# Graph attention with two adjacency products on one core: a mask matmul of twice the width, a reordered front, and a first product that begins with three blocks

**Trace summary.** How to read it: one execution, slowest core, us unless ns; L and a number is a source line. 1 busy time by engine, 2 the same in 40 slices (tenths; PEclk the granted TensorE clock), 3 DMA queues, 4 the chain that set the end, 5 groups by cost and what they waited for, 6 DMA issues and landing times.

```text
span 790.2 us, 30184 instructions
## 1 busy us (share of the span) xinstructions
PE 758.2 (96%) x14102; PEld 559.6 (71%) x14102; DVE 552.5 (70%) x808; ACT 449.0 (57%) x361; POOL 83.4 (11%) x142
## 2 busy tenths in 40 slices
PE   7899589999999999999999999999899999999997
PEld 3345289999999999999999999444344444444443
DVE  3066999999999999999999971599842222254333
ACT  0497895889888898888898860355421111000000
POOL 3044730000000000000000000233300000010111
PEclk9999879999999999999999999999999999999999
DMA  7896211111111112111111010121100000011111
GB/s 288 357 359 214 107 40 53 48 46 45 57 57 44 32 43 57 57 44 41 35 57 57 5 70 5 53 68 57 37 0 1 1 0 1 1 54 40 41 38 43
DMA packets 21755, 52.41 MB, mean 66 GB/s; under 512 B 2368, under 2 KB 3904, under 8 KB 19456
## 3 DMA queue, kind: packets, MB, share of 16 engines
q1 hardware_dynamic: 20928, 49.32, 18.1%
q10 hardware_dynamic: 704, 1.18, 0.4%
HBM read 44.34 MB, written 4.33 MB: 62 GB/s over the span
## 4 chain that ended last, share of the span: by engine, by line
PE 81%; DVE 7%; issue 5%; POOL 5%; DMA 1%; ACT 1%; SPq 0%; ACTq 0%; POOLq 0%; DVEq 0%
PE pb L1095 27%; PE pb L1030 17%; PE pb L1047 16%; PE pb L1045 16%; PE pb L892 2%; PE pb L1065 2%; DVE seq L818 1%; DVE stats L793 1%; DVE rows L805 1%; DVE rows L789 1%; DVE rows L803 1%; POOL vals L327 1%; POOL Wt L320 1%; DMA seq<-in_x_turned 1%; POOL Wt L325 1%
## 5 line engine op out<-in xcount | busy, mean ns | idle before, releaser
L380 ACT ACTIVATE big<-rows,negb 128x2048 int8<-128x2048 f32 x174 | 331.3, 1990 | 0.0
L1047 PE MATMUL pb<-vals,big 128*128 128x66 f16 x4096 | 256.3, 193 | 0.0
L1045 PE MATMUL pb<-vals,big 128*128 128x66 f16 x4096 | 256.2, 192 | 0.0
L1045 PEld LDWEIGHTS pb<-vals,big 128*128 128x128 fp8e4 x4096 | 253.7, 97 | 0.0
L1047 PEld LDWEIGHTS pb<-vals,big 128*128 128x128 fp8e5 x4096 | 253.5, 96 | 0.0
L579 DVE TENSOR_TENSOR big<-big,adjT 128x512 uint32<-128x512 uint32 x240 | 151.6, 682 | 0.8 <-ACT big L380 0.8
L1030 PE MATMUL pb<-vals,adjT 128*128 128x66 f16 x4096 | 134.2, 196 | 0.1
L1030 PEld LDWEIGHTS pb<-vals,adjT 128*128 128x128 fp8e4 x4096 | 132.3, 99 | 0.3 <-issue 0.2
L1095 PE MATMUL pb<-big,S 128*128 128x512 f16 x512 | 112.6, 383 | 2.6 <-ACT big L484 2.6
L1095 PE MATMUL pb<-big,adjT 128*128 128x512 f16 x512 | 110.7, 379 | 0.0
L574 DVE TENSOR_SCALAR big<-rows,negb 128x2048 uint8<-128x2048 f32 x82 | 104.8, 1282 | 0.0
(11 more groups left out here) (111 smaller groups left out, 542.3 us busy)
## 6 DMA issues: line engine op xcount, KB each, us to landing
big<-in_adj_turned SPq DMA_DIRECT2D x16, 1024.0 KB, 7.7
rows<-a_rows SPq DMA_DIRECT2D x60, 256.0 KB, 3.2
vals<-in_x SPq DMA_DIRECT2D x16, 256.0 KB, 2.5
out<-vals SPq DMA_DIRECT2D x16, 256.0 KB, 2.0
seq<-in_x_turned SPq DMA_DIRECT2D x3, 1024.0 KB, 12.3
rows<-in_L_gnn_W_seq SPq DMA_DIRECT2D x4, 256.0 KB, 4.3
rows<-a_rows ACTq DMA_DIRECT2D x4, 256.0 KB, 3.7
S<-adjT SPq DMA_DIRECT2D x1, 1024.0 KB, 5.3
```

The source lines that it names most:

```text
L380: act.activation(masks[:, slot, t, :].bitcast(i8), rows[:, 1 - slot, :], ACT.Sign, bias=negb[:, t, bass.ds(h, 1)], scale=-1.0).then_inc(ac ...
L1045: pe.matmul(bank[:, i * IW:i * IW + VC], mask.bitcast(fp8), vals[:, k, jb, 0:VC], start=False, stop=False, skip_group_check=True)
L1047: last = pe.matmul(bank[:, i * IW:i * IW + VC], mask.bitcast(fp8w), vals[:, k, jb, VC:GC], start=False, stop=(jb == NB - 1), skip_group_ch ...
```

**Old kernel.**

| what | us |
|---|---|
| time before, median of 3 runs (787.03 to 790.53) | 789.82 |
| the profiled execution's own time | 792.02 |
| its span in the profile | 790.2 |
| TensorE matmul busy | 758.2 (96%) |
| VectorE busy | 552.5 (70%) |
| ScalarE busy | 449.0 (57%) |

**Task.**

```python
# x (2048, 512), adj (2048, 2048), 0 or 1 with a share of 1 in 256; all float32
# layer 0: graph attention, H = 16 heads of DH = 32
seq = (x @ W_seq).reshape(N, H, DH)
score1 = jnp.einsum('nhd,d->hn', seq, a1)
score2 = jnp.einsum('nhd,d->hn', seq, a2)
scores = leaky_relu(score1[:, :, None] + score2[:, None, :], 0.2)
scores = scores + (1.0 - adj)[None] * -65500.0
attn = softmax(scores, axis=-1)
hidden = jnp.einsum('hij,jhd->ihd', attn, seq).reshape(N, 512)
x = layernorm(x + elu(hidden @ W_out + b_out))
# layer 1: S = (adj + adj.T) / 2 + I, scaled on both sides by deg ** -0.5
x = layernorm(x + (adj @ (dinv[:, None] * S * dinv[None, :])) @ x)
```

**Patch.**

- Heads: for three of the four row blocks of a PSUM bank, the two mask matmuls of 66 columns become one of 132 columns, mask read as fp8e4 alone. The fourth keeps the two matmuls (a bank has no room for four of the wide ones). The adjacency matmuls read and write two pieces of 33 columns. The sign moves from the values to the adjacency, so VectorE's step that wrote negated values goes; a step that adds the low sums of the wide blocks comes. ScalarE reads two low parts per head where it read one, and compares with a steep Relu, not Sign. In head 1's mask ScalarE compares 14 blocks, in head 0's 7 (it was 11 and 9).
- Front: the first four parts of x are issued by ScalarE's queue. Seven small matmuls run before the first projection. Seven blocks of x are projected before their banks are used again. The column sums and the matmuls for the fill stand ahead of the second half of the last projection. The first head's values of the last four blocks are made by VectorE, not GpSimd, and VectorE fills all four parts of the adjacency before it cuts the first one.
- Product 1 starts with three blocks in step, where there were two; each step waits for one block of z.

```diff
-IW = CH // IPB
+IW = GC
+WIDE = IPB - 1
 NACT = 11
 NDVE = NB - NACT
-NACT0 = 9
+NACT0 = 7
 NDVE0 = NB - NACT0
+NACT1 = 14
+NDVE1 = NB - NACT1
...
-ONE8 = 8.0
-ADJ1 = 2.0 ** -6
-S_SCALE = 2.0 ** -5
-QCUTS = [0, 4, 8, 12, 15, NB]
+MASK8 = 8.0
+ADJ8 = 136.0
+ADJ1 = -2.0 ** -6
+S_SCALE = -2.0 ** -5
+STEEP = 2.0 ** 40
+QCUTS = [0, 4, 8, 12]
 Q = len(QCUTS) - 1
 EARLY = KB - 1
-FIRST = 6
-SEQ_BANK = [0, 1, 3, 4, 5, 6] + [b % 2 for b in range(FIRST, NB)]
+FIRST = 7
+WARM = 7
+SEQ_BANK = [0, 1, 3, 4, 5, 6, 2] + [b % 2 for b in range(FIRST, NB)]
...
+        def wide_low(k):
+            return bass.AP(psum, (NG * k) * CH + VC, [[8 * CH, P], [CH, NG], [IW, WIDE], [1, VC]])
+
+        def last_low(k):
+            return psum[:, NG * k:NG * (k + 1), WIDE * IW + VC:WIDE * IW + VC + C]
+
+        def by_bank(t):
+            return t.rearrange("p (g i) c -> p g i c", g=NG)
...
+        def load_x(engine, q):
+            b0, b1 = XCUTS[q], XCUTS[q + 1]
+            engine.dma_start(xT[:, b0:b1, :, :].rearrange("p b k i -> p b (k i)"), x_turned[:, b0:b1, :])\
+                  .then_inc(x_in[q], 16)
...
-            load_x(0)
             for k in range(KB):
                 sp.dma_start(W[:, k, :], w_seq[k * P:(k + 1) * P, :]).then_inc(w_in[k], 16)
             sp.dma_start(a12[:, 0, :], a1.rearrange("(o d) -> o d", o=1).broadcast_to((P, DH))).then_inc(a12_in, 16)
             sp.dma_start(a12[:, 1, :], a2.rearrange("(o d) -> o d", o=1).broadcast_to((P, DH))).then_inc(a12_in, 16)
-            for q in range(1, len(XCUTS) - 1):
-                load_x(q)
+            for q in range(4, len(XCUTS) - 1):
+                load_x(sp, q)
...
-                pool.wait_ge(built, n)
-                pool.tensor_scalar(dst[:, :, GC:GC + VC].rearrange("p b (s c) -> p b s c", s=2),
-                                   dst[:, :, 0:GC].rearrange("p b (s k c) -> p b s k c", s=2, k=2)[:, :, :, 1, :],
-                                   -1.0, None, ALU.mult).then_inc(built, 1)
...
-                act.activation(masks[:, slot, t, :].bitcast(i8), rows[:, 1 - slot, :], ACT.Sign,
-                               bias=negb[:, t, bass.ds(h, 1)], scale=-1.0).then_inc(act_masked, 1)
+                act.activation(masks[:, slot, t, :].bitcast(i8), rows[:, 1 - slot, :], ACT.Relu,
+                               bias=steepb[:, t, bass.ds(h, 1)], scale=STEEP).then_inc(act_masked, 1)
 
             def late(k, heads):
                 act.wait_ge(group_done, (heads + 1) * NG)
                 act.wait_ge(low_read, heads)
-                act.activation(Rl[:, :, :], sums(k, 2), ACT.Copy, scale=1.0 / VLOW).then_inc(low_ok, 1)
+                act.activation(by_bank(Rl[:, :, :])[:, :, 0:WIDE, :], wide_low(k), ACT.Copy, scale=1.0 / VLOW).then_inc(low_ok, 1)
+                act.activation(by_bank(Rl[:, :, :])[:, :, WIDE, C:VC], last_low(k), ACT.Copy, scale=1.0 / VLOW).then_inc(low_ok, 1)
 
             def last_late(k, g):
-                blocks = slice(IPB * g, IPB * (g + 1))
                 act.wait_ge(group_done, H * NG + g + 1)
-                act.activation(Rl[:, blocks, :], sums(k, 2)[:, blocks, :], ACT.Copy, scale=1.0 / VLOW).then_inc(low_ok, 1)
-
-            for b in range(3):
-                near(b)
+                act.activation(by_bank(Rl[:, :, :])[:, g, 0:WIDE, :], wide_low(k)[:, g, :, :], ACT.Copy, scale=1.0 / VLOW).then_inc(low_ok, 1)
+                act.activation(Rl[:, IPB * g + WIDE, C:VC], last_low(k)[:, g, :], ACT.Copy, scale=1.0 / VLOW).then_inc(low_ok, 1)
...
+            for q in range(4):
+                load_x(act, q)
+            near(0)
+            near(1)
             act.wait_ge(abrow_mm, 4)
             act.activation(abrow, pb[AB_BANK][:, :], ACT.Copy).then_inc(abrow_ok, 1)
+            seq_out(0)
+            seq_out(1)
             act.wait_ge(abrow_ok, 1)
             for c in range(4):
                 act.dma_start(a_dram[:, c * CH:(c + 1) * CH], abrow[2 * H * c:2 * H * c + H, :]).then_inc(arow_out, 16)
-            for b in range(FIRST):
+            near(2)
+            for b in range(2, 7):
...
-            compare(1, 4, 0)
-            seq_out(15)
             act.wait_ge(sums_mm, 4)
             act.activation(sums16, pb[SUM_BANK][:, :], ACT.Copy).then_inc(sums_ok, 1)
-            for t in range(5, NACT0):
+            seq_out(15)
+            for t in range(4, NACT0):
...
-            head(0, 0, 16 * RQ)
+            head(0, 0, 16 * RQ, NACT1)
...
+            def last_values():
+
+                b0 = QCUTS[-1]
+                dve.wait_ge(seq_ok, NB)
+                dve.memset(seq[:, b0:, :, DH:C], 1.0).then_inc(last_ones, 1)
+                dve.wait_ge(last_ones, 1)
+                w, hi = Wt[:, b0:, :, :], vals[:, 0, b0:, 0:VC]
+                dve.tensor_tensor(w, seq[:, b0:, 0:1, :].broadcast_to((P, NB - b0, 2, C)),
+                                  vv[:, :, b0:, 0:1].rearrange("p k b o -> p b k o").broadcast_to((P, NB - b0, 2, C)),
+                                  ALU.mult).then_inc(weighted_ok, 1)
+                dve.wait_ge(weighted_ok, 1)
+                dve.tensor_scalar(hi, w.rearrange("p b k c -> p b (k c)"), 1.0 / VLOW, None, ALU.mult).then_inc(high_ok, 1)
+                dve.wait_ge(high_ok, 1)
+                dve.scalar_tensor_tensor(vals[:, 0, b0:, VC:GC], hi, -VLOW, w.rearrange("p b k c -> p b (k c)"),
+                                         ALU.mult, ALU.add).then_inc(vals_ok, 1)
...
-            whole_rows(3, 5)
+            whole_rows(3, 6)
             s_outs(16, NU)
-            whole_rows(5, NDVE0)
+            whole_rows(6, NDVE0)
             dve.wait_ge(s_ok, NU)
             dve.wait_ge(kept_ok, 32)
-            for c in range(NG):
+            empties(0)
+            filled(0)
+            last_values()
+            for c in range(1, NG):
                 empties(c)
                 filled(c)
-                if c == 2:
-                    dve.wait_ge(act_masked, NACT0)
-                    dve.wait_ge(dve_cmp, NDVE0)
-                    first_cut(0)
-            for c in range(1, NG):
+            dve.wait_ge(act_masked, NACT0)
+            dve.wait_ge(dve_cmp, NDVE0)
+            for c in range(NG):
                 first_cut(c)
             dve.wait_ge(deg_mm, 1)
...
-            def negated(slot, heads):
-                dve.wait_ge(rest_ok, heads)
-                dve.tensor_scalar(vals[:, slot, :, GC:GC + VC].rearrange("p b (s c) -> p b s c", s=2),
-                                  vals[:, slot, :, 0:GC].rearrange("p b (s k c) -> p b s k c", s=2, k=2)[:, :, :, 1, :],
-                                  -1.0, None, ALU.mult).then_inc(vals_ok, 1)
...
+            def lows(heads):
+                dve.wait_ge(scaled_ok, heads)
+                wide = by_bank(Nm[:, :, :])[:, :, 0:WIDE, :]
+                dve.tensor_tensor(wide, wide, by_bank(Rl[:, :, 0:C])[:, :, 0:WIDE, :], ALU.add).then_inc(low_read, 1)
+
             def whole(k, heads):
-                dve.wait_ge(scaled_ok, heads)
-                dve.tensor_tensor(Nm[:, :, :], sums(k, 0), Nm[:, :, :], ALU.add).then_inc(banks_read, 1)
+                dve.wait_ge(low_read, heads + 1)
+                dve.tensor_tensor(by_bank(Nm[:, :, :]), sums(k, 0), by_bank(Nm[:, :, :]), ALU.add).then_inc(banks_read, 1)
...
-                dve.wait_ge(rest_ok, heads - 1)
+                dve.wait_ge(vals_ok, heads + 1)
                 weighted(h + 1)
                 joined(slot, heads - 1)
+                high(slot, heads)
                 scaled(h - 1, heads - 1)
-                high(slot, heads)
+                rest(slot, heads)
+                lows(heads - 1)
                 whole(slot, heads - 1)
-                rest(slot, heads)
                 inverse(heads - 1)
-                negated(slot, heads)
                 divided(h - 1, heads - 1)
...
-                for s in range(NACT):
-                    slot_step(k, s, h + 1, NACT0 + NACT * h, NDVE0 + NDVE * h)
+                acts = NACT0 + NACT1 + NACT * (h - 1) if h else NACT0
+                cmps = NDVE0 + NDVE1 + NDVE * (h - 1) if h else NDVE0
+                nact = NACT if h else NACT1
+                for s in range(nact):
+                    slot_step(k, s, h + 1, acts, cmps, nact)
...
+            pe.wait_ge(consts, 3)
+            for n in range(WARM):
+                pe.matmul(pb[AB_BANK][:, 0:P], ones16[:, :], ones16[:, :], start=True, stop=True)
+            for b in range(FIRST - 1):
...
+            project(8, 0, KB)
+            pe.wait_ge(seq_ok, FIRST)
             add_rows(0, 4)
             turns(0, 4)
-            project(8, 0, KB)
...
-            project(15, 0, KB)
             add_rows(12, NB)
+            project(15, 0, 2)
             pe.wait_ge(sums_ok, 1)
             pe.wait_ge(s_ok, NU)
             for c in range(4):
                 pe.matmul(pb[S_BANK + c][:, :], pick[:, c, :], sums16, start=True, stop=True).then_inc(fill_mm, 1)
+            project(15, 2, KB)
...
+                        at = i * IW
```

(111 more changed lines are left out.)

24 lines of the change are left out of this document (7 added, 17 removed).

**Estimate beforehand.** The prediction took TensorE to set the pace in the heads, and VectorE's fills and cuts in head 0. Its terms, 11.5 + 8 + 2 + 2.5 - 1 = 23 us, gave 766.8 us; it predicted 767 us, between 758 and 777.

**Effect.** The kernel now needs 2.4% less time.

The changed kernel takes 770.9 us (median of 4 runs, 769.7 to 772.1) where the kernel before takes 790.2 us beside it: ratio 0.976, 95% interval 0.973 to 0.978, 19.3 us less. The forecast was 767 us. The time lies in the range, but three terms of the sum were off by a factor of about two or more: the heads gave much less than forecast, the earlier front and product 1 about twice as much.

The account below looks back on a forecast made before the run.

Parts of the forecast that it names:

- what the heads gain: All 16 heads: one matmul of 132 columns replacing two saves 3.8 ns for each of 192 pairs per head, 11.5 us.
- The price of the wide matmul: Mask matmuls in the heads: 132 columns were to take about 58.5 ns, at about 0.41 ns per column.
- The price of the pair: Mask matmuls in the heads: the two of 66 columns that a wide one replaces were priced at 62 ns.
- VectorE was judged rightly: Heads: VectorE's work per head stays, and its 1.4 us idle time each takes in the 0.7 us TensorE gives up.
- Values of head 0: In front of head 0: VectorE makes the last values instead of GpSimd; 8 us kept of TensorE's 11.2 us wait.
- VectorE's fills and cuts then pace head 0: Head 0: with VectorE full (9.96 of 10 us), its fills and cuts set the pace, leaving 8 of 11.2 us gained.
- Earlier x, warm clock and free bank: Front: these take most of the 3.2 us wait for a bank, later engines give some back; 2 us gained.
- Three blocks in product 1: Product 1: a third block fills TensorE's 2.65 us of idle time ahead of the last z; 2.5 us gained.
- The tail: Last group: its extra low read and sum cost some 1 us.

**Why the prediction had the time right and three of its terms wrong.**

The changed kernel takes 770.9 us, where 767 us were forecast (758 to 777). The main cause of the 19.3 us gained is the front: head 0's first mask matmul came 12.2 us earlier (99.7 us, from 111.9 us), of which VectorE making the last values of head 0 gave 6.3 us. Product 1 gave 4.6 us, and the wide matmul, the largest piece of the diff, only 3.6 us from head 0's first mask matmul to head 15's, because two side effects of its own layout took back most of what the width gave.

1. **The term that failed: what the heads gain.** The prediction priced a matmul of 132 columns by a straight line between those of 66 and of 512, 58.5 ns, saw 3.8 ns of saving for each pair (0.73 us per head), and summed to 11.5 us. The price of the wide matmul was right (58.5 ns in the trace). The price of the pair was a little high: its 31.1 ns per narrow matmul was a mean over all that TensorE did in a stretch, and the starts of the narrow mask matmuls before were 30.8 ns apart, so the pair saves 3.2 ns. And everything else in the heads was taken as unchanged, and was not. With the wide matmul issued as two of 66 columns in the same layout, the kernel took 784.9 us, 14 us more, and the mask part of a head 16.69 us, against 15.77 us with the wide one and 16.24 us before. So, within the new layout, the width gives 0.92 us per head, and the layout takes 0.45 us back by making the narrow matmuls 31.7 ns long on average where they had been 30.8. The adjacency matmuls, now in two pieces, take 0.14 us more. 0.92 - 0.45 - 0.14 = 0.33 us per head, where the trace has 0.32 us: 5 us in all, less a new wait and its slow stretch in head 15, 1.7 us.

2. **What in the layout costs it.** The rows of the values that TensorE streams had stood 396 bytes apart and stand 264 bytes apart since the negated copy went. With them 272 bytes apart (an edit that also moves the second slot by 128 bytes) a wide matmul took 57.5 ns (from 58.5), a narrow one 31.0 ns (from 31.6), a head 23.63 us (from 23.98), and the kernel 766.2 us, 4.7 us less. So 0.35 us per head came back, of the 0.59 us that had been lost. The loss sits on every second row: at 264 bytes the wide matmuls took 56.7 ns on rows of even number and 60.1 to 60.7 ns on odd ones, at 272 bytes 57.2 to 57.6 ns on all. At 272 bytes every row begins a multiple of 16 bytes behind the first, at 264 bytes only every second one; that this is the reason is not shown, and 396 bytes, where only every fourth does, was no slower on average. Nor does the distance cost every matmul: the adjacency matmul in one piece of 66 columns took 8.00 us per head at 264 bytes and 8.07 us in the kernel before at 396. In two pieces it takes 8.21 us, so the pieces cost 0.21 us per head; they are in the changed kernel because no negated copy stands side by side any more.

3. **VectorE was judged rightly.** Its work per head was said to stay, with 1.4 us of idle time to take up the shorter head. Its added step took 0.56 us where 0.53 was implied, the removed one had taken 0.41 us, and TensorE was still busy for all of 300 to 400 us. VectorE rose from 94% to 98%. In the kernel with rows 272 bytes apart it is at 99.6%, and TensorE waited 0.3 us for it once: a further saving on TensorE would hardly be had without one on VectorE.

4. **Values of head 0: 8 us forecast, 6.3 us found.** With GpSimd making the last values again the kernel took 777.5 us, 6.6 us more (5.2 us when each is held against the kernel before beside it), and the first mask matmul came 6.3 us later. GpSimd's chain is gone, as was said, and TensorE waits 4.3 us for VectorE's first fill and the values behind it. That VectorE's fills and cuts then pace head 0 the trace does not show: TensorE was busy for 9.96 us of the 10 us behind 90 us, at a granted clock of 0.79, and reached the first mask matmul just as the first cut was done.

5. **Earlier x, warm clock and free bank: 2 us forecast, 4 to 6 us found, a term mis-sized.** The prediction took most of a 3.2 us wait and expected later engines to give some of it back. The wait put back alone moved head 0 from 88.75 to 94.55 us and the time to 775.2 us, 4.3 us more; 0.55 us of the 5.8 us were there before the wait, and that execution was the slowest of four. A wait of about 3 us costs more than itself, because the clock was down behind it. In the kernel before, the four matmuls behind it took 3.6 us instead of 2.0; with the wait put back they took 3.8 us, and the next eight 1.9 us instead of 1.05. Little of it was made good further on (5.8 us of delay at head 0, of 6.6 us at 44 us). The loads on two queues and the seven warming matmuls gave a small rest: the block of 32 matmuls behind the first six projections began at 27.71 us, and had begun at 28.62 us. No run takes them out alone.

6. **Three blocks in product 1: 2.5 us forecast, 4.6 us found.** The same error: the idle time was counted and the clock behind it was not, though the profile before showed 0.91 for 560 to 580 us. With two blocks again the wait of 2.65 us came back and product 1 took 114.7 us instead of 110.5, with a granted clock of 0.95 and 0.96 in 40 us that had 1.00.

7. **The tail** was charged 1 us for the added read and sum of the last head; the stretch from head 15's mask part to product 1 got 0.6 us shorter, of which 0.46 us is the wide matmul itself. The added steps cost nothing that shows.

The heads fell 6 to 7.5 us short of the forecast, front and product 1 were together 4 us above it, and the tail 1 us. That the total came out within 4 us of the forecast is owed to misses that cancel.

What stays open is a wait of TensorE in the adjacency part of head 15, for which the profile names no releaser: 1.5 to 2.0 us in the changed kernel's execution and in five of the altered ones, where that part takes 1.6 to 3.7 us longer than in other heads; 0.2 us with the wide matmul issued as two, none before. The load of W_out (1 MB, 5.6 us) runs beside it, but it runs beside head 15's adjacency part in the kernel before too. What differs is in the DMA queue that the profile calls instruction. In the six executions with the wait, the packets of 16 KB on both sides of that load started 8.2 to 8.7 us apart, the longest distance in all heads, and the last matmul ahead of the wait started 0.2 to 0.6 us behind the late packet; in the kernel before they are at most 5.6 us apart. An instruction fetch held up by the load fits this; no run moves the load to test it.

**What to carry to other kernels.**

When a saving is the difference of two near prices (62 against 58.5 ns), look first at what the rewrite does to all the other instructions of the loop: here 0.9 ns on each narrow matmul, for the most part from the distance between rows of an operand, and 0.5 to 0.8 ns for splitting another in two pieces took back nearly two thirds. Take both prices from the starts of the very instructions, not from a mean over a stretch. A wait of TensorE is worth itself plus the stretch at half clock behind it: read both from the rows, here 3.2 + 1.7 us in the kernel before and 3.4 + 1.8 + 0.9 us with the wait put back. Give the operands that TensorE streams a pitch chosen by measurement, not the tightest one.

**What the runs showed of the hardware that was not expected.**

- The distance between the rows of the streamed fp16 operand changes a matmul's mean time, though each matmul reads only one row of it per partition: in the mask part, 66 columns took 31.7 ns at 264 bytes and 31.0 at 272 (30.8 at 396, in the kernel before), 132 columns 58.5 ns at 264 and 57.5 at 272. At 264 bytes the 132 columns took 56.7 ns on even rows and 60.1 to 60.7 on odd ones.
- An operand and a result in two pieces of 33 columns cost 0.8 ns more than one piece of 66 (8.21 against 8.00 us for 256 matmuls, at 264 bytes).
- GpSimd's steps on 33 elements took 0.24 to 0.30 us, or 2.1 to 2.4 us while VectorE worked through instructions of 2.29 us with two operands in SBUF.
- A TensorE wait of 2.65 us cost 4.2 us, and one of 3.4 us some 5 us, with a lower granted clock in the stretch behind (0.95 and 0.96 in 40 us, and 0.70 in 10 us, that had 1.00 without the wait).
